# The first feed-forward chunk is layer-normed during the first attention

### Which function is being tuned?

```python
Q = q @ Wq.T + bq; K = k @ Wk.T + bk; V = k @ Wv.T + bv
...
sim = jax.nn.softmax(jnp.where(causal, scores, -1e9), axis=-1)
att_h = jnp.einsum('bhqk,bhkd->bhqd', sim, V_).transpose(0, 2, 1, 3).reshape(Bq, Sq, D_MODEL)
att_h = _layer_norm(att_h + q, ln_g, ln_b)
ff = jax.nn.gelu(att_h @ W1.T + b1, approximate=False) @ W2.T + b2
return ff + att_h
...
# second layer: x @ q_w + q_b, rotary, softmax attention, projection, + residual
```

### Which lines change?

The buffers, semaphores and steps of the layer norm move from the feed-forward stage to a class `Rows`, whose buffers are held through both stages. `FirstRows` places the layer norm of chunk 0 in the last quad of the first attention: its loads ahead of the last half's maxima, its statistics on TensorE behind pairs 92 and 94 of 96, its squares on ScalarE behind the exponentials of pair 94, and its end before ScalarE copies and stores the last half's results. VectorE does its part behind the last maximum. The feed-forward stage then opens with its weights. The sums of batches 0 to 2 are inverted at the turn of the second half of a quad instead of the first, and stored a quad later. A further clearing of semaphores with a barrier follows the feed-forward stage. Lines that only rename are left out.

```diff
+class Rows:
+
+    PIECES = 2
+    PT = CH // PIECES
+    ADDED, TOTAL, CENTRE, SPREAD, DONE = 2, 3, 4, 5, 7 + KT
+
+    def __init__(self, m):
+        KTP = [P, self.PIECES, KT, self.PT]
+        self.h = m.sb("h", KTP)
+        self.aux = m.sb("aux", KTP)
+        self.xin = m.sb("xin", [P, KT, self.PT])
...
+    def summed(self, nc, dve, r, p):
+        h, done = self.h[:, p, :, :], r * self.DONE
+        dve.wait_ge(self.att_loaded[p], (r + 1) * 16)
+        dve.wait_ge(self.inverse_loaded[p], (r + 1) * (P // DH * 16))
+        nc.vector.tensor_tensor(h, h, self.aux[:, p, :, :], ALU.mult).then_inc(self.ln_dve[p], 1)
+        dve.wait_ge(self.ln_dve[p], done + 1)
+        dve.wait_ge(self.x_loaded, (self.PIECES * r + p + 1) * 16)
+        nc.vector.tensor_tensor(h, h, self.xin[:, :, :], ALU.add).then_inc(self.ln_dve[p], 1)
+
+    def totalled(self, nc, dve, r, p):
+        dve.wait_ge(self.ln_dve[p], r * self.DONE + self.ADDED)
+        nc.vector.tensor_reduce(self.aux[:, p, 0, :], self.h[:, p, :, :].rearrange("p k n -> p n k"), AX.X, ALU.add
+                                ).then_inc(self.ln_dve[p], 1)
+
+    def centred(self, nc, dve, r, p, mean):
+        h = self.h[:, p, :, :]
+        dve.wait_ge(self.ln_stat[p], 2 * r + 1)
+        nc.vector.tensor_tensor(h, h, self.spread(mean[:, 0:self.PT]), ALU.subtract).then_inc(self.ln_dve[p], 1)
+
+    def square(self, nc, act, r, p):
+        act.wait_ge(self.ln_dve[p], r * self.DONE + self.CENTRE)
+        nc.scalar.activation(self.aux[:, p, :, :], self.h[:, p, :, :], ACT.Square).then_inc(self.squared[p], 1)
+
+    def deviation(self, nc, dve, r, p):
+        dve.wait_ge(self.squared[p], r + 1)
+        nc.vector.tensor_reduce(self.dev[:, p, :], self.aux[:, p, :, :].rearrange("p k n -> p n k"), AX.X, ALU.add
+                                ).then_inc(self.ln_dve[p], 1)
+
+    def statistic(self, nc, pe, k, r, p, to):
+        pe.wait_ge(self.ln_dve[p], r * self.DONE + (self.TOTAL, self.SPREAD)[k])
+        nc.tensor.matmul(to[:, 0:self.PT], self.mean_f[:, :], (self.aux[:, p, 0, :], self.dev[:, p, :])[k], start=True, stop=True
+                         ).then_inc(self.ln_stat[p], 1)
+
+    def root(self, nc, act, r, p, var):
+        act.wait_ge(self.ln_stat[p], 2 * r + 2)
+        nc.scalar.activation(self.dev[:, p, :], var[:, 0:self.PT], ACT.Sqrt, bias=self.eps[:, :]).then_inc(self.rooted[p], 1)
+
+    def scaled(self, nc, dve, r, p, var):
+        h, dev = self.h[:, p, :, :], self.dev[:, p, :]
+        dve.wait_ge(self.rooted[p], r + 1)
+        nc.vector.reciprocal(dev, dev).then_inc(self.ln_dve[p], 1)
+        dve.wait_ge(self.ln_dve[p], r * self.DONE + self.SPREAD + 1)
+        nc.vector.tensor_tensor(h, h, self.spread(dev), ALU.mult).then_inc(self.ln_dve[p], 1)
+
+    def shifted(self, nc, dve, r, p):
+        dve.wait_ge(self.ln_dve[p], r * self.DONE + self.SPREAD + 2)
+        for k in range(KT):
+            h = self.h[:, p, k, :]
+            nc.vector.tensor_scalar(h, h, self.gain[:, k:k + 1], self.shift[:, k:k + 1], ALU.mult, ALU.add
+                                    ).then_inc(self.ln_dve[p], 1)
+
+    def high(self, nc, act, r, p):
+        act.wait_ge(self.ln_dve[p], (r + 1) * self.DONE)
+        nc.scalar.activation(self.y_hi[r % 2][:, :, p * self.PT:(p + 1) * self.PT], self.h[:, p, :, :], ACT.Copy
+                             ).then_inc(self.y_hi_ready, 1)
+
+    def low(self, nc, engine, pool, r, p):
+        cols = slice(p * self.PT, (p + 1) * self.PT)
+        pool.wait_ge(self.y_hi_ready, self.PIECES * r + p + 1)
+        engine.tensor_tensor(self.y_lo[r % 2][:, :, cols], self.h[:, p, :, :], self.y_hi[r % 2][:, :, cols].bitcast(FP32),
+                             ALU.subtract).then_inc(self.y_ready, 1)
...
+class FirstRows:
+
+    def __init__(self, nc, rows, att, inverse, x, w):
+        self.nc, self.rows, self.att, self.inverse, self.x, self.w = nc, rows, att, inverse, x, w
+
+    def loads(self, sp):
+        r = self.rows
+        for to, src in ((r.gain, self.w["g"]), (r.shift, self.w["beta"])):
+            sp.dma_start(to[:, :], src).then_inc(r.vec_loaded, 16)
+        r.load_x(sp, self.x, 0, 0)
+        for p in range(r.PIECES):
+            r.load_att(sp, self.att, 0, p)
+            r.load_inverse(sp, self.inverse, 0, p)
+
+    def second_load(self, sp):
+        r = self.rows
+        sp.wait_ge(r.ln_dve[0], r.ADDED)
+        r.load_x(sp, self.x, 0, 1)
+
+    def statistics(self, pe, k, banks):
+        for p in range(self.rows.PIECES):
+            self.rows.statistic(self.nc, pe, k, 0, p, banks[p])
+
+    def squares(self, act):
+        for p in range(self.rows.PIECES):
+            self.rows.square(self.nc, act, 0, p)
+
+    def finish(self, act, banks):
+        for p in range(self.rows.PIECES):
+            self.rows.root(self.nc, act, 0, p, banks[p])
+        for p in range(self.rows.PIECES):
+            self.rows.high(self.nc, act, 0, p)
+
+    def low_parts(self, pool):
+        for p in range(self.rows.PIECES):
+            self.rows.low(self.nc, self.nc.gpsimd, pool, 0, p)
+
+    def vector(self, dve, banks):
+        nc, r = self.nc, self.rows
+        dve.wait_ge(r.vec_loaded, 32)
+        for p in range(r.PIECES):
+            r.summed(nc, dve, 0, p)
+            r.totalled(nc, dve, 0, p)
+        for p in range(r.PIECES):
+            r.centred(nc, dve, 0, p, banks[p])
+        for p in range(r.PIECES):
+            r.deviation(nc, dve, 0, p)
+        for p in range(r.PIECES):
+            r.scaled(nc, dve, 0, p, banks[p])
+            r.shifted(nc, dve, 0, p)
...
-    INVERTED = [(b + 1) * QUADS + 2 for b in range(B - 1)]
+    INVERTED = [2 * ((b + 1) * QUADS + 2) + 1 for b in range(B - 1)]
...
+    EARLY_AT = (N // 2 - 4, N // 2 - 2)
...
             for n in range(NQ):
+                if early is not None and n == NQ - 1:
+                    for x in range(2):
+                        sp.wait_ge(att_stored[x], 16 * QUADS)
+                    sp.wait_ge(inverse_stored, 16)
+                    early.loads(sp)
                 put_maxima(2 * n + 1)
...
-                if inverse is not None and b >= 0 and quad == 2:
+                if inverse is not None and b >= 0 and quad == 3:
                     sp.wait_ge(packed_ready, b + 1)
                     sp.dma_start(packed_lines(inverse, b), packed[:, :]).then_inc(inverse_stored, 16)
...
+            if early is not None:
+                early.second_load(sp)
...
+            if early is not None:
+                early.low_parts(pool)
...
+                if early is not None and pair == N // 2 - 2:
+                    early.squares(act)
+            if early is not None:
+                early.finish(act, [s_bank[:, p, :] for p in range(2)])
             copy_acc(HALVES - 1)
...
+            if early is not None:
+                early.rows.constants(dve)
...
-                if inverse is not None and order[i][1] == "turn" and half % NCH == 0 and half // NCH in INVERTED:
-                    b = INVERTED.index(half // NCH)
+                if inverse is not None and order[i][1] == "turn" and half in INVERTED:
+                    b = INVERTED.index(half)
                     dve.wait_ge(packed_loaded, 16 * (b + 1))
                     nc.vector.reciprocal(packed[:, :], packed[:, :]).then_inc(packed_ready, 1)
...
+            if early is not None:
+                early.vector(dve, [s_bank[:, p, :] for p in range(2)])
...
+                    if early is not None and pair in EARLY_AT:
+                        pe.wait_ge(early.rows.consts, 2)
+                        pe.wait_ge(s_free, len(order))
+                        early.statistics(pe, EARLY_AT.index(pair), [s_bank[:, p, :] for p in range(2)])
...
-            load_att(0, 0)
-            load_inverse(0, 0)
-            load_x(0, 0)
-            load_att(0, 1)
-            load_inverse(0, 1)
             load_weights(0)
-            sp.wait_ge(ln_dve[0], ADDED)
-            load_x(0, 1)
             load_weights(1)
             load_weights(2)
             load_weights(3)
...
-            for p in range(PIECES):
-                low_parts(0, p)
...
-            for to, src in ((b1, w["b1"]), (b2, w["b2"]), (gain, w["g"]), (shift, w["beta"]), (bq, w["bq1"])):
+            for to, src in ((b1, w["b1"]), (b2, w["b2"]), (bq, w["bq1"])):
                 act.dma_start(to[:, :], src).then_inc(vec_loaded, 16)
-            act.wait_ge(vec_loaded, 80)
-            act.wait_ge(consts, 2)
-            high_weights(0)
-            square(0, 0)
-            square(0, 1)
-            root(0, 0)
-            high_weights(1)
-            y_high(0, 0)
-            root(0, 1)
-            high_weights(2)
-            y_high(0, 1)
+            for k in range(AHEAD):
+                high_weights(k)
+            act.wait_ge(vec_loaded, 48)
...
-            dve.memset(mean_f[:, :], 1.0 / D).then_inc(consts, 1)
-            dve.memset(eps[:, :], LN_EPS).then_inc(consts, 1)
-            dve.wait_ge(vec_loaded, 80)
```

(134 more changed lines are left out.)

53 lines of the change are left out of this document (13 added, 40 removed).

### What did one profiled run look like?

The page is one execution under the profiler, slowest core; times in us unless marked ns, Lnnn a source line. Parts: engine busy times, 40 slices in busy tenths (PEclk is TensorE's granted clock), DMA queues, the critical chain, the costliest instruction groups (busy, mean ns, idle before and its releaser), DMA issues. The chain is left out here.

```text
span 3191.3 us, 41319 instructions
## 1 busy us (share of the span) xinstructions
PE 2921.6 (92%) x15424; PEld 1893.1 (59%) x15424; DVE 1881.5 (59%) x2979; ACT 1275.5 (40%) x2341; POOL 1411.3 (44%) x628
## 2 busy tenths in 40 slices
PE   4999996998999994999999999959999999999947
PEld 3788884554555443787778877724444444444435
DVE  6566564665666545655555554367777777777433
ACT  1121220655555552322222222116666666666611
POOL 4131321655656560101111111047867867866655
PEclk8999996998999996999999999969999999999979
DMA  6656565554444405533343232244234242332069
GB/s 202 214 191 233 175 211 130 126 123 104 121 108 108 108 26 155 154 94 107 112 120 97 90 115 89 69 126 112 59 76 98 57 114 57 86 75 58 17 209 287
DMA packets 248957, 384.11 MB, mean 120 GB/s; under 512 B 20689, under 2 KB 125138, under 8 KB 248786
## 3 DMA queue, kind: packets, MB, share of 16 engines
q1 hardware_dynamic: 223170, 310.97, 35.4%
q0 software_dynamic: 15168, 53.50, 5.4%
q10 hardware_dynamic: 10448, 17.32, 1.6%
HBM read 254.32 MB, written 126.88 MB: 119 GB/s over the span
## 5 line engine op out<-in xcount | busy, mean ns | idle before, releaser
L838 ACT ACTIVATE att_probs<-att_t_bank 128x512 f32<-128x512 f32 (+3 forms) x1792 | 858.3, 558 | 598.3 <-PE att_t_bank L945 586.7
L793 POOL TENSOR_TENSOR att_probs<-att_probs 128x2048 f32<-128x2048 f32 (+1 forms) x224 | 885.1, 3952 | 404.2 <-PE att_acc L963 402.3
L869 DVE TENSOR_REDUCE att_row_max<-att_s_bank 128x1 f32<-128x512 f32 (+3 forms) x1024 | 644.9, 635 | 389.8 <-PE att_s_bank L924 287.5
L924 PE MATMUL att_s_bank<-att_ks,att_qs 96*128 96x512 f32 (+3 forms) x1792 | 736.6, 422 | 71.2 <-DMA att_ks<-scratch_k1l 33.3
L945 PE MATMUL att_t_bank<-att_qs,att_ks 97*128 97x512 f32 (+3 forms) x1792 | 700.9, 403 | 19.9 <-DMA att_qs<-att_neg_max 14.6
L924 PEld LDWEIGHTS att_s_bank<-att_ks,att_qs 96*128 96x128 f32 x1792 | 349.7, 197 | 444.8 <-issue 151.5
L869 DVE TENSOR_REDUCE att_unit_max<-att_s_bank 128x1 f32<-128x512 f32 (+3 forms) x768 | 472.6, 615 | 85.9 <-PE att_s_bank L924 42.9
L963 PE MATMUL att_acc<-att_probs,att_vs 128*32 128x512 f32 (+3 forms) x3584 | 428.4, 571 | 0.0
L945 PEld LDWEIGHTS att_t_bank<-att_qs,att_ks 97*128 97x128 f32 x1792 | 347.6, 196 | 76.2 <-ACT att_probs L838 23.5
L1268 POOL TENSOR_TENSOR ffn_y_lo<-ffn_h,ffn_y_hi 128x1024 fp32r<-128x1024 f32 x16 | 39.3, 2455 | 653.6 <-ACT ffn_y_hi L1316 653.6
L1347 ACT ACTIVATE ffn_gelu<-ffn_hid,ffn_b 128x512 f32<-128x512 f32 x128 | 88.3, 690 | 482.8 <-PE ffn_hid L1543 482.8
(11 more groups left out here) (154 smaller groups left out, 3865.1 us busy)
## 6 DMA issues: line engine op xcount, KB each, us to landing
ffn_w_lo<-scratch_w_low SPq DMA_DIRECT2D x112, 256.0 KB, 2.7
scratch_v<-proj_full SPq DMA_DIRECT2D x64, 256.0 KB
att_qs<-scratch_q0h SPq DMA_DIRECT2D x64, 256.0 KB, 7.0
att_ks<-scratch_k0h SPq DMA_DIRECT2D x32, 512.0 KB, 9.6
att_vs<-scratch_v SPq DMA_DIRECT2D x32, 512.0 KB, 4.8
scratch_att<-att_att_sb ACTq DMA_DIRECT2D x64, 256.0 KB, 3.6
att_qs<-scratch_q1h SPq DMA_DIRECT2D x64, 256.0 KB, 7.9
att_ks<-scratch_k1h SPq DMA_DIRECT2D x32, 512.0 KB, 10.0
```

Source lines behind the costliest of these rows:

```text
L793: nc.gpsimd.tensor_tensor(to, to, probs[:, (g + 1) % PROBS, :, 0:w2], ALU.add).then_inc(added, 1)
L838: nc.scalar.activation(probs[:, g % PROBS, h, 0:w], t_bank[:, u % TBANKS, 0:w], ACT.Exp, scale=SCALE).then_inc(exps, 1)
L869: nc.vector.tensor_reduce(to[:, half % 2, h * HT + t:h * HT + t + 1], s_bank[:, i % SBANKS, 0:w], AX.X, ALU.max).then_inc(s_free, 1)
L924: last = nc.tensor.matmul(to[:, 0:w], qs[0:ROWS, n % RING, hf, h, t * P:(t + 1) * P], ks[0:ROWS, n % RING, h, k0:k0 + w], start=True, stop ...
```

### What were the times without the change?

| what | us |
|---|---|
| median time of a launch | 3203.38 |
| the profiled launch: its own time | 3193.01 |
| the profiled launch: span of the trace | 3191.3 |
| TensorE busy in the span | 2921.6 (92%) |
| VectorE busy in the span | 1881.5 (59%) |
| TensorE busy, 1180 to 1190 (end of `att0`) | 9.29 of 10 |
| TensorE busy, 1200 to 1210, 1210 to 1220, 1220 to 1230, 1230 to 1240 | 0.00, 1.19, 2.44, 1.22 of 10 |
| TensorE busy, 1250 to 1270 (`ffn` under way) | 20.00 of 20 |
| a statistic of chunk 1 to 7 (L1536): two TensorE products of 256 columns, median of each | 0.377 |
| granted TensorE clock, 1180 to 1190; 1200 to 1250; 1270 to 1300 | 1.00; 0.50; 1.00 |

### What was predicted before the run?

It took TensorE to be bound by a hole of about 46 us between the two stages. Starting 31 us earlier, less perhaps 2 us given back, nets about 29 us: forecast 3174 us, range 3160 to 3188.

### What happened to the run time?

The kernel now needs 1.3% less time.

The changed kernel takes 3158.11 us (median of six runs, 3154.65 to 3171.14) against 3204.7 us of the kernel before (six runs, 3192.25 to 3211.32): a ratio of 0.9867, with a 95% interval of 0.9848 to 0.9887, which is 42.6 us (36 to 49) of 3204.7. The two profiled launches differ by 37.5 us of span; the one of the kernel before, at 3193.01 us, was among its shorter ones.

What follows compares the result with a forecast made beforehand.

Steps and rivals of the forecast that it cites:

- the seam: Between first attention and feed-forward: stage opens near 1209.5 instead of 1201.2, TensorE starts near 1216.5 instead of 1247.25, 31 us earlier.
- Moving the inversion of the sums by half a quad I price at nothing.: In the first attention: inverting finished batches' sums half a quad later was claimed to change the time by nothing.
- the end of the layer norm: Behind the attention's last products: inversion, scaling and shift of both pieces, 8.7 us, ending near 1204, before ScalarE's last copies.
- From the opening to the first product: Feed-forward opening: first product waits only for one weight piece's load, cast and subtraction; 7 us allowed.
- the statistics: In the attention's last part: four small layer norm statistics on TensorE, an estimated 3 us.
- slightly later first weight pieces give back perhaps 2 us: Feed-forward stage: later first weight pieces, together with an extra barrier behind the stage, lose perhaps 2 us.
- The extra barrier: Behind the feed-forward stage: one more barrier, counted within the perhaps 2 us given back with the later weight pieces.
- The feared stall: First attention: late chunk 0 loads or VectorE stall TensorE and ScalarE; a stall of 45 us would give about 3220 us.

### Why was the prediction right in its direction and low in its size?

**The main cause of the measured outcome.** 42.6 us were gained (ratio 0.9867, interval 0.9848 to 0.9887), and it is two gains of about the same size. The layer norm of chunk 0 left the seam between the stages: with this part alone the kernel took 3177.05 us against 3199.56 (ratio 0.9933). And the first attention lost three waits for the sums of a finished batch: with the inversion alone moved half a quad later the kernel took 3176.68 us against 3199.56 (ratio 0.9928). The forecast was 29 us, from the first of them alone. Taken from the 3203.38 us that the forecast began with, the ratio gives 3160.8 us, at the lower edge of the forecast 3160 to 3188; the measured median of 3158.11 lies 2 us under it. That the forecast came so near is luck: the gain that it counted was some 8 us smaller than forecast, and one that it priced at nothing added 23.

**The step that failed: "Moving the inversion of the sums by half a quad I price at nothing."** The prediction looked at the 0.95 us that the inversion takes on VectorE and not at what it waits for. In the kernel before, the load of the sums stood behind 4 MB of other loads on the same queue; VectorE stood 14.9 us in three waits for it, TensorE stopped behind VectorE, and went on with 0.63 us per product instead of 0.40 until its clock was back. The three halves concerned (a half is 512 queries of four heads) were 24.6 us too long. That it was the load's place on the queue, and not the inversion's in VectorE's order, a third kernel shows: with the old order and the sums merely loaded first it took 3178.63 us against 3199.49 (ratio 0.9942). The Trainium skill, in "DMA: Bandwidth & Descriptors", under "Queues, rings and completion order", states an order that fits: on each DMA engine a queue's descriptors are consumed in the order of the ring. This trace agrees: with the load last, the first wait ended 16 us after its issue; with the load first, there was none.

**Right in its outcome, in part by luck: the seam.** The prediction let the stage open about 8 us later, because the end of the layer norm stands ahead of ScalarE's last copies. That path is right: the time from TensorE's last attention product to the opening grew from 4.58 to 12.86 us, by 8.3. But two errors cancel in it. The end of the layer norm took VectorE 11.6 us, not the 8.7 forecast, and it began earlier: the second statistics ran 5.8 us ahead of the attention's last product, not 1.6. From the opening to the first product it allowed 7 us; 6.84 were measured. TensorE started 30.95 us sooner after its last attention product, against a forecast of 31 us.

**Named and left out of the sum: the statistics.** The prediction priced four statistics at 3 us of TensorE and did not take them off. They were busy for 2.3 us, and the end of the attention became 3.5 us longer; of that, about 1.7 us are due to a stretch of 3.5 us at the lower clock, 1.2 GHz, with TensorE busy, which the launch with the early layer norm alone did not have (there it was 1.8 us longer). What brought the clock down there is open.

**Mis-sized: "slightly later first weight pieces give back perhaps 2 us", the extra barrier included.** It was 10.3 us, in the feed-forward stage alone. 4.8 lie in its opening: the first three weight pieces are no longer all split by the time TensorE begins, and the wait for the third, its cast and a table load stand ahead of the first gelu on ScalarE; some 1.7 of them are again a stretch at the lower clock. 5.5 lie behind the opening and are slower products on the rows of the even chunks, at 394 to 398 ns instead of 389, a term that the prediction did not have. By the stretches of the two traces the seam and what hangs on it are thus worth 30.95 - 3.5 - 10.3 = 17 us. The same sum for the trace with the early layer norm alone is 31.04 - 1.83 - 9.0 = 20 us, and its runs give 21 us (14 to 29), where 29 were forecast; the waits in the attention made up for that and more. The extra barrier cost nothing that can be seen: from the last gelu to the end both traces take 1139 us.

**The feared stall did not come.** The strongest way to the other side was that VectorE or the loads come late and TensorE and ScalarE stall on statistics and squares inside the attention. Over the last half, where this would show, TensorE's waits are much the same as before, 2.8 us in two waits for GpSimd and 1.2 in four for ScalarE (3.0 and 1.2 before), and none of them is for a statistic; ScalarE has none for the squares.

**Why a wait cost more than its length.** The first wait of 7.85 us made its half 11.1 us longer. TensorE stood still from 772.2 to 780.1; the granted clock was 1.00 up to 776, 0.50 (1.2 GHz) from 777 to 786, and 1.00 (2.4 GHz) from 787, so TensorE worked at the lower level for 7 us after the stop. The Trainium skill, "TensorE: Matmul & The Clock Gate", under "Part 1: The HAM clock gate", describes a gate that halves the rate when the engine has been idle; the rows of this stop agree with that. Behind the other two waits the clock was 0.50 as well, from 941 to 947 and from 1101 to 1111. In the kernel before and in the one with the early layer norm alone, each of the six halves grew by 2.6 to 3.7 us more than its wait of 2.85 to 7.85 us. Over the whole first attention up to its last half 15.1 us of the gain are time in which TensorE no longer stands still, and 9.8 us are the same products done in less busy time.

### What carries over to other kernels?

An operation that moves in an in-order engine is priced by what it waits for, not by its duration: before a move is called free, ask the trace what the engine's idle time in front of it ended on. A small load that an engine will soon need belongs ahead of the bulk loads on its queue, or its use far enough behind them; here 64 KB behind 4 MB stopped VectorE, and TensorE behind it. And work moved out of a seam has a tail: look at which of the stores that close the stage stands behind it, and at what the next stage had been doing meanwhile.

### What did the runs show of the hardware?

Products that differ only in which buffer the moving operand lies in differed in time: 389 ns in the median from the stage's own buffers, 393 to 398 ns from the buffers held through both stages, in all three kernels that hold them; the stretch from the sixteenth gelu to the last was 4.8 to 5.6 us longer in these. Shifting the stage's own buffers by 32 bytes did not remove it, and what does is open.

VectorE's 128x1024 multiplication of the rows by their inverse deviations took 1.23 us at 1231.93 in the kernel before, where GpSimd was idle, and 2.89 us at 1182.80 in the kernel after, where GpSimd worked on a 128x1024 subtraction from 1182.27 to 1184.61; with the early layer norm alone it was again 2.89 us beside the same subtraction. That GpSimd is the reason is not shown by a run of its own.

The three waits were not the same in the two kernels that have them: 7.85, 2.85 and 4.22 us in one launch of the kernel before, 7.37, 5.96 and 4.90 in one with the early layer norm alone.
